# Attention and experts kernel: the wide maxima's mask moves into VectorE's instructions, and the router's choice is made by replacing the largest logits

## What was changed

Three things. The mask of the wide blocks is no longer put into PSUM by a matmul: the score matmuls write alone, and VectorE adds a mask of 256 columns (128 zeros, then the causal mask) and takes the maximum in one instruction for each head. The router's four best experts are no longer found by indices and comparisons: the four largest logits are replaced by a very low number in a copy, the exponentials of both the full and the emptied logits are taken (two of them, side by side), and the gates are their difference over the sum. Two of the last gate steps are now GpSimd's. And the middle part of the split of q and k, a cast, is ScalarE's from the third batch on, a unit later. With them, the copy of the second half's maxima comes one unit later in most turns.

```diff
 # VectorE, maxima
                         if u < 2:
-                            src = psum[:, BANK_M + t % MB, :].rearrange("p (j k) -> p j k", j=2)
-                            dst = mx[turn.side(1)][:, 1, J * g + 2 * u:J * g + 2 * u + 2]
+                            dve.wait_ge(m_max, maxima_done(c, t - 2) if t >= 2 else maxima_done(c - 1, UNITS + t - 2))
+                            for n in range(2):
+                                h = J * g + 2 * u + n
+                                nc.vector.tensor_tensor_reduce(masked[:, 2 * (t % 4) + n, :], psum[:, BANK_M + t % MB, S * n:S * n + S],
+                                                               fut_w[:, :], 1.0, -3.0e38, ALU.add, ALU.max,
+                                                               mx[turn.side(1)][:, 1, h:h + 1]).then_inc(m_max, 1)
                         else:
                             src = psum[:, BANK_M + t % MB, :].rearrange("p (j k) -> p j k", j=J)
                             dst = mx[turn.side(1)][:, 0, J * g:J * g + J]
-                        nc.vector.tensor_reduce(dst, src, AX, ALU.max).then_inc(m_max, 1)
+                            nc.vector.tensor_reduce(dst, src, AX, ALU.max).then_inc(m_max, 1)
 # TensorE, maxima
-                    mm(v[:, :, P:2 * P], id_b[:, :], fut[:, :].unsqueeze(1).to_broadcast([P, 2, P]), start=True, stop=False,
-                       skip_group_check=True)
                     for n, h in enumerate(heads):
-                        last = mm(v[:, n, :], q_op[side][0:MROW0, h, P:2 * P], k_op[side][0:MROW0, h, :], start=False,
-                                  stop=(n == 1), skip_group_check=True)
+                        last = mm(v[:, n, :], q_op[side][0:MROW0, h, P:2 * P], k_op[side][0:MROW0, h, :], start=True, stop=True)
 # VectorE, the router's choice
+                    nc.vector.tensor_copy(lgs[:, :, 0, 0:NR], lg).then_inc(r_step, 1)
                     after(2)
-                    for a in range(QB):
-                        nc.vector.max_index(top_i[:, a, :], top[:, a, :], lg[:, a, :]).then_inc(r_step, 1)
-                    nc.vector.tensor_tensor(lgm[:, :, :], lg, top[:, :, 0:1].to_broadcast([P, QB, NR]), ALU.subtract)\
-                        .then_inc(r_step, 1)
+                    nc.vector.tensor_copy(top4[:, :, 0:TOPK], top[:, :, 0:TOPK]).then_inc(r_step, 1)
                 if t == 7:
                     after(4)
-                    nc.vector.tensor_tensor(is_top[...], exno[...], top_i[...], ALU.is_equal).then_inc(r_step, 1)
-                if t == 8:
+                    for a in range(QB):
+                        nc.vector.match_replace(lgs[:, a, 1, :], top4[:, a, :], lgs[:, a, 0, :], NONE).then_inc(r_step, 1)
                     after(6)
-                    nc.vector.tensor_reduce(chosen[:, :, :], is_top[:, :, :, :], AX, ALU.add).then_inc(r_step, 1)
+                    nc.vector.tensor_tensor(lgm[:, :, :, :], lgs[:, :, :, 0:NR],
+                                            top[:, :, 0:1].unsqueeze(3).to_broadcast([P, QB, 2, NR]), ALU.subtract).then_inc(r_step, 1)
+                if t == 9:
                     dve.wait_ge(r_exp, count(c + 1))
-                    nc.vector.tensor_reduce(exs[:, :], ex[:, :, :], AX, ALU.add).then_inc(r_step, 1)
-                if t == 9:
+                    nc.vector.tensor_reduce(exs[:, :], ex[:, :, 0, :], AX, ALU.add).then_inc(r_step, 1)
                     after(8)
                     nc.vector.reciprocal(rexs[:, :], exs[:, :]).then_inc(r_step, 1)
-                    nc.vector.tensor_tensor(gsel[:, :, :], ex[:, :, :], chosen[:, :, :], ALU.mult).then_inc(r_step, 1)
-                    nc.vector.tensor_tensor(gate[...], gsel[...], rexs[...], ALU.mult).then_inc(r_step, 1)
 # GpSimd, the gates
                         pool.wait_ge(r_step, count(RSTEPS * (c + 1)))
+                        nc.gpsimd.tensor_tensor(gsel[:, :, :], ex[:, :, 0, :], ex[:, :, 1, :], ALU.subtract).then_inc(g_step, 1)
+                        nc.gpsimd.tensor_tensor(gate[...], gsel[...], rexs[...], ALU.mult).then_inc(g_step, 1)
 # ScalarE
-                    if t == 0 and c is not None:
+                    if t == (0 if last_scores(turn) else 1) and c is not None:
                         read_maxima(c, 1)
+                    c = turn.batch(0)
+                    if t == QK_TICK + 2 and c is not None and c >= 2:
+                        act.wait_ge(qk_less, 2 * c + 2)
+                        nc.scalar.copy(qk2[turn.side(0)][:, 1:5:3, :], qk_res[:, :, :]).then_inc(qk_mid, 1)
-                    if t == 7 and c is not None:
+                    if t == 8 and c is not None:
-                        nc.scalar.activation(ex[:, :, :], lgm[:, :, :], ACT.Exp).then_inc(r_exp, 1)
+                        nc.scalar.activation(ex[:, :, :, :], lgm[:, :, :, :], ACT.Exp).then_inc(r_exp, 1)
 # VectorE, projection
-                dve.wait_ge(qk_less, count(2 * c + 2))
-                nc.vector.tensor_copy(qk[:, 1:5:3, :], qk_res[:, :, :]).then_inc(qk_mid, 1)
+                if c < 2:
+                    dve.wait_ge(qk_less, count(2 * c + 2))
+                    nc.vector.tensor_copy(qk[:, 1:5:3, :], qk_res[:, :, :]).then_inc(qk_mid, 1)
 # TensorE, the transposes of the maxima
-                        if t == 0:
+                        if t == (0 if last_scores(turn) else 1):
                             transpose_maxima(turn, c, 1)
```

More of the change, by code:

```diff
@@ L100, in xattn_moe_kernel @@
         id_b = sb("id_b", [P, P], BF16)
-        fut = sb("fut", [P, P], BF16)
+        fut_w = sb("fut_w", [P, S], BF16)
+        fut = fut_w[:, P:S]
+        masked = sb("masked", [P, 8, S], BF16)
         spr_b = sb("spr_b", [3 * NR, NCH - 1, P], BF16)
@@ L162, in xattn_moe_kernel @@
         top = sb("top", [P, QB, 8], F32)
-        top_i = sb("top_i", [P, QB, 8], U32)
-        lgm = sb("lgm", [P, QB, NR], F32)
-        ex = sb("ex", [P, QB, NR], F32)
+        FILL, NONE = 4, -3.0e38
+        lgs = sb("lgs", [P, QB, 2, NR + FILL], F32)
+        top4 = sb("top4", [P, QB, 8], F32)
+        lgm = sb("lgm", [P, QB, 2, NR], F32)
+        ex = sb("ex", [P, QB, 2, NR], F32)
         exs = sb("exs", [P, QB], F32)
         rexs = sb("rexs", [P, QB], F32)
-        is_top = sb("is_top", [P, QB, NR, TOPK], F32)
-        chosen = sb("chosen", [P, QB, NR], F32)
         gsel = sb("gsel", [P, QB, NR], F32)
@@ L213, in xattn_moe_kernel @@
                                                                    sem("spr_zero"), sem("hrow_zero"))
+        fill_set = sem("fill_set")
+        fut_zero = sem("fut_zero")
         gt_ps, gt_read = sem("gt_ps"), sem("gt_read")
@@ L218, in xattn_moe_kernel @@
         out_done, unused = sem("out_done"), sem("unused")
-        RSTEPS = 11
+        RSTEPS = 9
         block = stack.enter_context(nc.Block())
@@ L245, in last_scores, with maxima_done @@
             return isinstance(turn.at, int) and turn.at == NB + 1
+        def maxima_done(c, t):
+            return count(20 * c + 5 * (t // 3) + 2 * (t % 3))
         def exp_units(turn, t):
@@ L286, in xattn_moe_kernel @@
         users = {
-            BANK_A: [("qk", 0, qk_less, 2, 2), ("router", 4, r_step, RSTEPS, 5), ("v", 1, v_read, 1, 1), ("gates", 4, gt_read, 1, 2)],
+            BANK_A: [("qk", 0, qk_less, 2, 2), ("router", 4, r_step, RSTEPS, 3), ("v", 1, v_read, 1, 1), ("gates", 4, gt_read, 1, 2)],
             BANK_B: [("max1", 2, mt_read, 2, 2), ("xn2", 4, xh_done, 1, 1), ("max0", 1, mt_read, 2, 1), ("rden", 3, att_done, 1, 1),
@@ L396, in _ @@
             nc.gpsimd.memset(ones_b[:, :], 1.0).then_inc(ones_set, 1)
+            nc.gpsimd.memset(fut_w[:, 0:P], 0.0).then_inc(fut_zero, 1)
+            nc.gpsimd.memset(lgs[:, :, :, NR:], NONE).then_inc(fill_set, 1)
+            nc.gpsimd.memset(top4[:, :, TOPK:], NONE).then_inc(fill_set, 1)
             nc.gpsimd.memset(rden_h[:, :], 0.0).then_inc(pads_set, 1)
@@ L447, in turn_of @@
                         pool.wait_ge(r_step, count(RSTEPS * (c + 1)))
+                        nc.gpsimd.tensor_tensor(gsel[:, :, :], ex[:, :, 0, :], ex[:, :, 1, :], ALU.subtract).then_inc(g_step, 1)
+                        pool.wait_ge(g_step, count(3 * c + 1))
+                        nc.gpsimd.tensor_tensor(gate[:, :, :], gsel[:, :, :], rexs[:, :].unsqueeze(2).to_broadcast([P, QB, NR]),
+                                                ALU.mult).then_inc(g_step, 1)
+                        pool.wait_ge(g_step, count(3 * c + 2))
                         nc.gpsimd.tensor_copy(g_parts[:, :, 0, :], gate[:, :, :]).then_inc(g_step, 1)
-                        pool.wait_ge(g_step, count(c + 1))
+                        pool.wait_ge(g_step, count(3 * c + 3))
                         nc.gpsimd.tensor_tensor(g_parts[:, :, 1, :], gate[:, :, :], g_parts[:, :, 0, :].bitcast(F32), ALU.subtract)\
@@ L586, in turn_of @@
                     c = turn.batch(4)
-                    if t == 7 and c is not None:
-                        act.wait_ge(r_step, count(RSTEPS * c + 5))
```

(33 more changed lines are left out.)

## The computation

```python
x = x + attention(layernorm(x), ctx, ctx)       # x, ctx: (8, 256, 128)
    # A = q k^T / sqrt(8), -inf above the diagonal; w = softmax(A); out = (w v) Wo^T + bo
x = x + ffn(layernorm(x))
    # shared = sum over 2 experts of gelu(x up^T) down^T
    # probs = softmax(x router_w^T); topk_p, topk_i = top_k(probs, 4)
    # gate = zeros.at[topk_i].add(topk_p)
    # routed = sum over 16 experts of (gelu(x up^T) * gate) down^T
```

## Where the time went without the edit

| | before |
|---|---|
| median of 3 runs | 227.21 us (225.5 to 228.1) |
| the profiled execution: time, span | 224.78 us, 222.9 us |
| TensorE matmul, busy | 189.6 us (85%) |
| TensorE weight load, busy | 139.7 us (63%) |
| VectorE, busy | 172.6 us (77%) |
| ScalarE, busy | 146.7 us (66%) |
| GpSimd, busy | 94.0 us (42%) |
| chain that ended last | TensorE 55%, VectorE 18%, issue 10%, ScalarE 6% |
| mean granted TensorE clock | 0.984 |

### Profiler output for the unedited kernel

One profiled execution on the slowest core, in us unless ns is written; L12 is line 12 of the kernel. 1 busy time (PEld: TensorE's weight loads), 2 busy tenths in 40 slices (PEclk: granted clock), 3 DMA queues, 4 the chain that ended last, 5 costly groups with the idle time before them and its releaser, 6 DMA issues.

```text
span 222.9 us, 4917 instructions
## 1 busy us (share of the span) xinstructions
PE 189.6 (85%) x1610; PEld 139.7 (63%) x1610; DVE 172.6 (77%) x456; ACT 146.7 (66%) x277; POOL 94.0 (42%) x177
## 2 busy tenths in 40 slices
PE   0650979899799999999999998779969989999992
PEld 0330657667567777777777784457847858787871
DVE  5559796976788989989899995237777688787781
ACT  8373315767567676776776868865947976777661
POOL 8429901895546647466475566721111000000000
PEclk9999988999999999999999999999979999999999
DMA  3387303032331331322312300100000010010011
GB/s 79 92 256 229 94 23 92 12 105 68 82 102 45 93 92 47 104 62 76 97 42 80 88 4 4 29 6 24 4 1 0 3 49 0 0 47 0 0 49 47
DMA packets 23735, 12.97 MB, mean 58 GB/s; under 512 B 4696, under 2 KB 23400, under 8 KB 23712
## 3 DMA queue, kind: packets, MB, share of 16 engines
q1 hardware_dynamic: 23616, 12.65, 20.5%
q0 software_dynamic: 96, 0.03, 0.1%
HBM read 3.86 MB, written 1.05 MB: 22 GB/s over the span
## 4 chain that ended last, share of the span: by engine, by line
PE 55%; DVE 18%; issue 10%; ACT 6%; SPq 5%; DMA 3%; POOL 2%; DVEq 0%; ACTq 0%; POOLq 0%
DVE sb_mx L754 6%; PE psum L942 6%; PE psum L903 4%; PE psum L924 3%; PE psum L860 3%; PE psum L863 3%; PE psum L861 3%; PE psum L843 3%; PE psum L844 3%; PE psum L845 3%; PE psum L852 3%; DMA sb_x<-in_x 2%; PE psum L910 2%; PE psum L900 2%; PE psum L945 2%
## 5 line engine op out<-in xcount | busy, mean ns | idle before, releaser
L754 DVE TENSOR_REDUCE sb_mx<-psum 128x2 f32<-128x512 f32 (+1 forms) x96 | 62.9, 679 | 9.7 <-PE psum L910 5.9
L565 ACT ACTIVATE sb_probs<-psum 128x512 f32<-128x512 f32 x96 | 55.6, 604 | 19.1 <-PE psum L924 18.0
L420 POOL TENSOR_SCALAR_AFFINE_SELECT sb_probs<-sb_probs 128x256 f32<-128x256 f32 (+1 forms) x96 | 45.0, 483 | 36.9 <-ACT sb_probs L565 36.3
L645 DVE TENSOR_TENSOR sb_probs<-sb_probs,psum 128x512 f32<-128x512 f32 x32 | 21.9, 684 | 11.1 <-ACT sb_probs L509 10.8
L509 ACT ACTIVATE sb_probs<-psum 128x512 f32<-128x512 f32 x36 | 21.5, 599 | 13.2 <-PE psum L845 13.1
L903 PE MATMUL psum<-sb_qk_op 96*128 96x256 bf16 x128 | 26.0, 286 | 0.0
L900 PE MATMUL psum<-sb_fut,sb_id_b 128*128 128x256 bf16 x64 | 18.4, 287 | 8.4 <-issue 6.9
L924 PE MATMUL psum<-sb_qk_op 128*128 128x256 bf16 x128 | 24.4, 272 | 0.9 <-ACT sb_probs L565 0.7
L652 DVE TENSOR_TENSOR sb_hid_l<-sb_probs,sb_hid_h 128x512 fp32r<-128x512 f32 x36 | 24.7, 686 | 0.3
L515 ACT CAST sb_hid_h<-sb_probs 128x512 fp32r<-128x512 f32 x36 | 22.2, 616 | 2.9 <-DVE sb_probs L645 2.9
L942 PE MATMUL psum<-sb_probs,sb_v_op 128*32 128x256 f32 x256 | 20.5, 391 | 0.8 <-ACT sb_o_raw L540 0.8
(11 more groups left out here) (113 smaller groups left out, 402.0 us busy)
## 6 DMA issues: line engine op xcount, KB each, us to landing
sb_qk_op<-sb_qk SPq DMA_DIRECT2D x96, 64.0 KB
sb_ctx<-in_ctx_t SPq DMA_DIRECT2D x8, 128.0 KB, 2.3
sb_num<-sb_o_raw SPq DMA_DIRECT2D x8, 128.0 KB, 2.1
out<-sb_o_raw SPq DMA_DIRECT2D x4, 256.0 KB, 2.3
sb_x<-in_x SPq DMA_DIRECT2D x3, 256.0 KB, 5.8
sb_probs<-in_rup_t SPq DMA_DIRECT2D x1, 512.0 KB, 5.8
sb_probs<-in_rdown SPq DMA_DIRECT2D x1, 512.0 KB, 6.2
sb_x<-in_x SPq DMA_DIRECT2D x2, 128.0 KB, 2.4
```

The source lines that it names most:

```text
L420: nc.gpsimd.affine_select(out=v, in_=v, compare_op=ALU.is_ge, fill=0.0, base=0, pattern=[[0, v.shape[1]], [1, P]], channel_multiplier=-1). ...
L565: nc.scalar.activation(probs[g][:, u * BANK:(u + 1) * BANK], psum[:, BANK_S + n % SB, :], ACT.Exp, scale=float(DH) ** -0.5).then_inc(s_exp, 1)
L645: nc.vector.tensor_tensor(hid[buf[k]], gel[buf[k]], psum[:, 3 + k % 2, :], ALU.mult)\
L754: nc.vector.tensor_reduce(dst, src, AX, ALU.max).then_inc(m_max, 1)
```

## Forecast, written ahead of the run

It took VectorE to bound the steady middle, TensorE no longer limiting: about 15.5 us a batch against 14.4, over six batches 6 us, a little hidden, so 4.5 us more: 231.5 us, range 223 to 240.

## Measured

New time over old: 1.0065, so slower.

The changed kernel takes 225.53 us (median of 19 runs, 224.01 to 227.68). The kernel before, measured again beside it, takes 224.71 us (19 runs, 221.88 to 228.1). The ratio is 1.0065, 95% interval 1.0036 to 1.0093: slower by about 1.5 us. The single profiled executions of the kernel before and after lie 2.4 us apart (spans 222.9 and 225.3 us).

What follows compares the result with a forecast made beforehand.

Steps and rivals of the forecast that it cites:

- Two engines are nearly full in the middle, and TensorE gets 0.9 us a batch free: Steady middle, 25 us from 85 us: TensorE busy 24.67 us, VectorE 23.87 us; losing mask matmuls frees TensorE about 0.9 us a batch.
- Each masked maximum is two instructions, the second about 82 ns: VectorE, wide blocks: writing the maximum is a second instruction of 82 ns behind a main one of about 424 ns.
- Sixteen of them cost 8.1 us, 2.6 us more than eight reductions: VectorE, each batch: sixteen 256-column masked maxima take 8.1 us, against 5.4 us for eight 512-column reductions at 679 ns.
- 1.0 us of small steps leaves VectorE: VectorE, each batch: middle cast (427 ns) and four small steps leave, two short copies come; 1.0 us off altogether.
- VectorE works 15.3 us a batch, which becomes 15.5 us long: Steady middle: VectorE gains a net 1.6 us a batch, to 15.3 us; the batch goes from 14.4 to about 15.5 us.
- the strongest way to the other side: Middle: maximum's write nearly free, VectorE near 13.9 us, batch 14.1 us, time about 224.5 us; faster by over 1% given 0.25.
- The last sum: Whole kernel: 15.5 against 14.4 us a batch over six batches makes 6 us; a little hidden, so 4.5 us more.
- The part after 150 us changes little: Feed-forward part after 150 us, and the first two batches: little change, as they wait for other things.

## Looking back

### Why the prediction had the side right, and its size and cause wrong

The changed kernel is slower by a factor of 1.0065 (1.0036 to 1.0093), 225.53 against 224.71 us. Forecast were 4.3 us more, 231.5 us against the 227.21 us known then. Slower was right, but for a reason that did not happen.

**The main cause.** The new way of choosing experts puts two more GpSimd steps on the path to TensorE's gate transposes, and in the last three turns of the pipeline, which have no maxima any more, this delay costs time. With these two steps on VectorE in the last three batches only, the changed kernel took 223.42 us, 0.997 of before (0.993 to 1.001) instead of 1.0065. With the whole old router and the rest of the change it took 221.91 us, 0.995. With two idle GpSimd steps added to that kernel in the last three batches it took 226.87 us, 1.014 (1.006 to 1.021). The new router without the rest of the change took 227.62 us, 1.021. So the change is a gain of about 0.5%, from the mask, and a larger loss from the router.

The profiles show two ways in which the delay costs. One is the wait itself: TensorE waited 0.58 us for the gates in the first of the three turns and 1.38 us in the last, instead of nothing and 0.45 us. The other is the clock. The changed kernel ran at half rate for 3.4 us in each of the three turns, the kernel before in the middle one only, and behind the last transpose this made the same work take 36.90 instead of 35.21 us. The delay is more than the two steps, 0.6 us from start to start: in each of the three turns it also moved a step of the gates' split (GpSimd splits the gates into a rounded part and the rest before TensorE transposes them) to a time when VectorE subtracts one SBUF tile from another, and there it took 0.58 to 0.66 us instead of 0.21 to 0.25 us.

The steps of the prediction, one by one:

- *Two engines are nearly full in the middle, and TensorE gets 0.9 us a batch free.* Nearly: over two whole batches TensorE's work fell from 14.42 to 13.62 us a batch, 0.8 us.
- *Each masked maximum is two instructions, the second about 82 ns.* Right: 417 and 81 ns. The Trainium skill, VectorE: DVE Perf Modes, section "Two Vector instructions with no wait between them", states that an operation with an accumulator output is a main instruction and an accumulator read, and this trace agrees, with 78 of each.
- *Sixteen of them cost 8.1 us, 2.6 us more than eight reductions.* This is the step that failed. It added durations. The starts lie 0.35 us apart, since the read goes along with the next main instruction, so sixteen cost 5.5 us. The eight reductions, with starts 0.60 us apart, cost 4.8 us. The extra is 0.7 us, and with the mask moved alone VectorE was busy for 0.3 us more a batch and the kernel took 222.11 us, 0.995 of before (0.991 to 1.000).
- *1.0 us of small steps leaves VectorE.* By mean durations it is 0.8 us: the router's steps behind the maximum sum to 1.9 us a batch before and 1.6 us after, and the cast takes 0.43 us with it. VectorE's busy time shows less. It was 14.00 us a batch with the mask alone, 13.82 us with mask and cast, and 14.00 us again with the new router on top. The new router took nothing off VectorE.
- *VectorE works 15.3 us a batch, which becomes 15.5 us long.* It works 14.00 us, and the batch is 14.25 us long, from 14.58 us. VectorE gained 0.3 us of work and lost 0.65 us of idle time, as it no longer waits for TensorE. This is what the prediction had named as the strongest way to the other side, with 13.9 us of work and a batch of 14.1 us, so the middle is where the change gains. The last sum was loose besides: 1.1 us over six batches is 6.6 us, not 6, and 4.5 us more than 227.21 is 231.7 us.
- *The part after 150 us changes little.* This failed too, and it hid the cause. It was put at nothing. Of the profiled execution's 2.4 us, batches 4 to 7 lost 1.3 us, the way from there to the last gate transpose 1.0 us, and the rest 1.7 us, against gains of 1.6 us ahead of them. The prediction had counted the moved gate steps as work that VectorE is rid of, and never followed them to the engine that waits for them.

Still open: how much of the loss is the wait itself and how much the clock in a typical run, as only one execution of each kernel has a trace. In the one with the two idle steps 1.8 us of the 3.4 us lost in the last turns came where the clock was full throughout. The mean granted clock over the whole launch does not decide it. It was 0.980 over all runs of the changed kernel and 0.979 over those of the one with the gate steps on VectorE in the last three batches, and at the same mean of 0.974 to 0.977 the first took 225.09 to 226.67 us and the second 223.20 to 223.96 us. In the latter's profile a stretch of 6.8 us at half clock lies around 30 us, and of the last turns only one has any, so where the stretches lie may be what matters. Whether the rest of the new router (the exponential one unit later, the longer subtraction) costs anything is not settled by the run times: 0.997 against 0.995 with the old one is within the intervals. The profiles show a little in the steady middle, a batch of 14.06 us with the old router, 14.14 us with the new one and its last two steps on VectorE, and 14.25 us with them on GpSimd. The late copy of the second half's maxima was not tried apart.

### What to carry to other kernels

Price a run of short VectorE instructions by the distance of their starts in the timeline, not by their durations: here 0.35 us against 417 plus 81 ns. Take the distance to the next instruction's start, also behind the last of a run: half the length of two reductions gave 0.64 us, their starts lie 0.60 us apart. When a step moves to another engine, follow the value to whoever waits for it in every phase of the kernel, the draining last turns above all: the same two steps cost nothing that the run times show in five batches and 2.1 us in three. A change of two parts should be run as two: here one part gained 0.5% and the other lost 2.1% alone.

### What the runs showed of the hardware that was not expected

- The accumulator read (81 ns) started at the same time as the next instruction of its kind, and cost no time of its own between them: the masked maxima start 0.35 us apart, and behind a plain product of 256 columns with one factor in PSUM the next instruction starts after 0.34 us.
- TensorE's granted clock fell to half (1.2 GHz) for some 3.4 us in several executions near the end of waits in the last turns or right after them, and the matmuls of 512 columns then started 0.43 us apart instead of 0.23 us. A wait alone doesn't decide it. A wait of 2.17 us in the second last turn was followed by half clock in the kernel before and not in the one with mask, cast and old router, and the wait of 1.45 us for the last gates with two idle GpSimd steps was not followed by it, while 1.38 us in the changed kernel was. The Trainium skill, TensorE: Matmul & The Clock Gate, section "Part 1: The HAM clock gate", says that the clock has two levels and is set by how busy TensorE has been; by that rule, longer waits make the lower level likelier. The profiles agree in part, with three stretches in the last turns after the change, one before, and none with the mask and the old router, but also one only with the two idle steps.
- A delay of two GpSimd steps, 0.3 us each, on a path that TensorE waits for cost about 4 us in all (1.014 against 0.995). Part of it was a step right behind them that took 0.56 to 0.67 us instead of 0.21 to 0.25 us. This happened in the last three turns of all three kernels with two more GpSimd steps there (the changed kernel, the new router alone, the idle steps), nine times in nine, and each time the step began while VectorE was subtracting one SBUF tile from another (0.68 us) and ended about 0.1 us after it. A step that began beside VectorE's product of the same size with one factor in PSUM took 0.21 to 0.25 us. What the two engines share there was not tested by a run of its own.
